# Reordering the block loop of an edge-list kernel and loading its index records on their own

## The chip, the cores and the metric

The kernel runs on one core of one Trainium2 chip. The metric is the device time of one launch in microseconds (us). The engines are named as in the profile: PE (TensorE), DVE (VectorE), ACT (ScalarE), POOL (GpSimd), SP (SyncE, which here only issues DMAs).

## The reference

Four graph layers over the same 3125 nodes and 103125 edges (sorted by target, self-loops last), each added to `x`:

```python
edge_index = jnp.stack([src, dst])
h = jnp.maximum(_layernorm(x, axis=-1), 0.0)
x = x + _L0_gnn_ref(h, edge_index, ...)               # attention over the incoming edges of each node, 4 heads
x = x + _L1_gnn_ref(h, edge_index, edge_type_9, ...)  # sum over edges, with an embedding per edge type, then a GRU cell
x = x + _L2_gnn_ref(h, edge_index, ...)               # degree-normed sum over edges with two batch norms
x = x + _L3_gnn_ref(h, edge_index, ...)               # mean over edges, twice
```

(`h` is normed anew ahead of each.) The attention layer:

```python
e = jax.nn.leaky_relu(alpha_src[src] + alpha_dst[dst], NEG_SLOPE)
emax = jax.ops.segment_max(e, dst, num_segments=n)
ee = jnp.exp(e - emax[dst])
denom = jax.ops.segment_sum(ee, dst, num_segments=n)
msg = h[src] * (ee / (denom[dst] + SM_EPS))[:, :, None]
out = jax.ops.segment_sum(msg, dst, num_segments=n).reshape(n, OUT) + bias
```

## The kernel before, in words

After a short phase that computes the edge records and a table of the projected nodes in DRAM, `phase_edges` runs one loop over 25 blocks of 128 target nodes (`NB`). It does two things at once. First, it counts the edges between all pairs of nodes: a block has 8 count tiles (`BC`, 16 targets each) of 128x392, each the sum of five products of one-hot matrices. Second, it does the attention of the block's 128 nodes in 4 groups (`BA`) of 32 nodes with up to 1152 edges each. The last block has only 2 groups and 4 count tiles. The three later layers are products with the count matrix and come after the loop (from 1302 us on in the trace of before).

The order on each engine is written out by hand in a function `body(b, i, hb, k, first, last)` per engine; `i` is the half of the double buffers. Semaphores tie the engines together. One block, b, takes these steps (line numbers of the profile):

- SP: `load_records` (L411) loads block b+1's records: per group two register loads of the window's position (`reg_load`), then 4 DMAs, `arec` (source index and type, L421), `dst_in` (target, L422) and two `crec` (for the counts, L424). All of them count on one semaphore, `rec_in`. After them, in the same queue, come the stores of the count tiles (L444, L445) and of the transposed tiles (`store_turned`, L456).
- POOL: 9 indirect gathers per group (L509), 36 per block, from the table into `slot[i]`, of 128 rows each. POOL works one block ahead: the gathers of block b+1's group g first wait until `message` of block b-1's group g has read the same slots.
- DVE: `onehots(b, j)` (L883, L884; 5 of each) makes the one-hot matrices of count tile j; `maximum(b, g)` (L889) reduces the scores of a group; `new_shifts` (L900 to L912), `logits` (L919 to L925), `weigh` (L931, two halves) and `merge` (L938, L940) belong to the softmax of block b-1; `prepare` (L867, L869) makes the target mask `dmask` of block b+1, `types` (L876) its edge types.
- ACT: `evacuate(b, j)` (L685 to L687) copies count tile j out of PSUM in f32 and bf16 and counts overflow; it waits until the stores of tile j-2 have left the staging buffer (`stored`). `take_turned` (L694) copies the transposed tile, `widen(b, g)` (L701) widens the gathered score column of group g for PE, `turn_outside` (L708) makes `outside`, `exponents` (L712 to L716) the exponentials, `take_masks` (L721) copies the transposed mask `emask`.
- PE: `count(b, j)` (L562), `turn(b, j)` (L570, transposes tile j from its bf16 copy), `scores(b, i, hb, g)` (L581, L582: 18 products into three PSUM banks, after `widen`), `expand` (L588), `message(b-1, g)` (L597), `turn_masks` (L604, into the same three banks), `top_by_node` (L609).

The stored-wait on ACT, for instance, is this line of `evacuate`:

```python
need(act, stored[s], at(k, IN_PASS["stored"], (b * (BC // 2) + j // 2) * 32))
```

Of the kernel before, what the change touches and what calls it, by code (L numbers as in the profile page):

```python
# [14 lines left out]
P = 128  # L15
N, D, E = 3125, 128, 103125
# [10 lines left out]
NA = S // GA  # L27
TA = 9
# [27 lines left out]
def gnn_program(nc, t, out):  # L56
    ctx = ExitStack()
    with ctx:
# [244 lines left out]
        def phase_edges():  # L303
# [12 lines left out]
            rec_in = [sem(f"l_rec_in{i}") for i in range(2)]  # L316
            gathered = [[sem(f"l_gathered{i}_{g}") for g in range(BA)] for i in range(2)]
# [4 lines left out]
            REC_ALL = 16 * (2 * BA + BC)  # L322
            REC_LAST = 16 * (2 * LASTA + LASTC)
            IN_PASS = {"rec0": (NB // 2) * REC_ALL + REC_LAST, "rec1": (NB // 2) * REC_ALL, "stored": NC_ // 2 * 32,
# [51 lines left out]
            with nc.Block() as block:  # L376
                @block.sync
                def _(sp):
# [33 lines left out]

                    def load_records(b, i, n=BA):

                        for g in range(n):
# [5 lines left out]
                            sp.dma_start(arec[i][:, g, :, :], att_rec[bass.ds(e0, WA), :].rearrange("(p t) k -> p t k", p=P)).then_inc(rec_in[i], 16)  # L421
# [4 lines left out]
                    def run(k):  # L426
                        def body(b, i, hb, k, first=False, last=False):
                            if not last:
                                if not first:
# [28 lines left out]
                        if k is not None:  # L458
                            sp.wait_ge(passes_ready, k + 1)
                            sp.sem_inc(sp_step, 1)  # L460
                        load_records(0, 0)
# [11 lines left out]
                def _(pool):  # L473
# [47 lines left out]
                def _(pe):  # L521
# [31 lines left out]
                    def run(k):  # L553
# [57 lines left out]
                        def body(b, i, hb, k, first=False, last=False):  # L611
# [9 lines left out]
                            turn(b, 1)  # L621
                            if last:
                                for g in range(BA):
                                    message(b - 1, 1 - i, g)
                                count(b, 3)
                                turn(b, 2)
# [7 lines left out]
                            count(b, 3)  # L634
                            turn(b, 2)
# [938 lines left out]
```

## Time and profile before

| | us |
|---|---|
| median of 3 runs (1987.28 to 1992.39) | 1991.84 |
| the profiled execution | 1986.52 |
| its span, first to last instruction | 1984.8 |
| busy: PE | 1375.2 |
| busy: DVE | 1060.4 |
| busy: POOL | 897.7 |
| busy: ACT | 710.3 |

The busy times are sums over the whole span; the block loop fills it only from 87 to 1299 us, and POOL's gathers lie in that part alone. The mean granted clock of TensorE is 0.845 of full speed. An engine is idle in front of an instruction until its releaser is done; the page names it in brackets.

### The profile page before, as it was taken

The numbers are of one execution on the slowest core, as the hardware profiler recorded it, in microseconds if no ns is written. First come the engines' busy times: TensorE is split into PE (matmuls) and PEld (weight loads), VectorE is DVE, ScalarE is ACT, GpSimd is POOL, SyncE is SP. The second block draws the span as 40 slices with busy tenths as digits, with TensorE's granted clock in tenths as the row PEclk, the third lists the DMA queues.
The fourth block names the chain that finished last, engine by engine and source line by source line (L and its number), as shares of the span: only waits on it lengthen the run. The fifth ranks groups of instructions, "written<-read, shape, count | busy, mean of one in ns | idle before, by whom it ended". The sixth has DMA issues, their size and how long they took to land. (4 is left out here: it accounts for less than half of the span.)

```text
span 1984.8 us, 29886 instructions
## 1 busy us (share of the span) xinstructions
PE 1375.2 (69%) x8773; PEld 912.9 (46%) x8773; DVE 1060.4 (53%) x3264; ACT 710.3 (36%) x1449; POOL 897.7 (45%) x917
## 2 busy tenths in 40 slices
PE   2056677766667666666777777626999499499896
PEld 2035555555555555555555555513433344344443
DVE  6356666667666666666767677565004510620402
ACT  4044444444444444444444444406742300300000
POOL 2277777777777777777777777210000000000000
PEclk9578888888888888888888888867988799799898
DMA  5245555445444555554544445303520154154452
GB/s 137 64 103 126 124 124 124 123 123 126 124 123 125 130 130 134 130 130 124 124 122 123 122 124 127 87 2 130 196 72 0 65 174 158 65 179 154 162 197 70
DMA packets 238104, 237.09 MB, mean 119 GB/s; under 512 B 147528, under 2 KB 206789, under 8 KB 237901
## 3 DMA queue, kind: packets, MB, share of 16 engines
q1 hardware_dynamic: 209699, 176.60, 29.6%
q0 software_dynamic: 28352, 59.86, 14.0%
q8 instruction: 24, 0.39, 0.1%
q14 instruction: 29, 0.24, 0.0%
HBM read 152.49 MB, written 83.85 MB: 119 GB/s over the span
## 5 line engine op out<-in xcount | busy, mean ns | idle before, releaser
L509 POOL DMA_INDIRECT arena<-table,arena x882 | 860.1, 975 | 338.5 <-issue 263.4
L581 PE MATMUL psum<-ident,arena 128*128 128x128 f32 x882 | 262.8, 389 | 331.1 <-ACT arena L701 331.1
L1068 PE MATMUL psum<-arena 128*128 128x512 bf16 (+2 forms) x2100 | 407.3, 355 | 13.7 <-issue 13.1
L581 PEld LDWEIGHTS psum<-ident,arena 128*128 128x128 f32 x882 | 177.4, 201 | 382.3 <-ACT arena L701 284.3
L884 DVE TENSOR_SCALAR arena<-arena 128x392 bf16<-128x392 int16 x980 | 326.3, 333 | 0.0
L685 ACT ACTIVATE arena<-psum 128x392 f32<-128x392 f32 x196 | 98.4, 502 | 631.4 <-PE psum L562 518.9
L1068 PEld LDWEIGHTS psum<-arena 128*128 (+2 forms) x2100 | 186.2, 98 | 228.1 <-issue 21.1
L889 DVE TENSOR_REDUCE arena<-psum 128x1 f32<-128x1152 f32 x98 | 132.8, 1356 | 244.2 <-PE psum L582 241.0
L883 DVE TENSOR_SCALAR arena<-arena 128x128 bf16<-128x128 int16 x980 | 248.4, 253 | 4.3 <-PE psum L562 3.9
L582 PE MATMUL psum<-arena 128*128 128x128 bf16 x882 | 248.0, 291 | 0.0
L562 PE MATMUL psum<-arena 128*128 128x392 bf16 x980 | 232.4, 376 | 0.0
L597 PE MATMUL psum<-arena 128*32 128x141 f32 x1764 | 216.7, 298 | 9.3 <-DVE arena L931 9.3
L597 PEld LDWEIGHTS psum<-arena 128*32 128x32 f32 x1764 | 180.1, 116 | 40.6 <-DVE arena L931 9.5
L931 DVE TENSOR_TENSOR arena<-arena,psum 128x2304 f32<-128x2304 f32 x49 | 124.9, 2550 | 93.2 <-ACT arena L716 93.2
L570 PE MATMUL psum<-identb,arena 128*98 128x128 bf16 x784 | 80.9, 229 | 87.5 <-ACT arena L694 86.8
L562 PEld LDWEIGHTS psum<-arena 128*128 128x128 bf16 x980 | 102.5, 116 | 73.4 <-issue 39.4
L570 PEld LDWEIGHTS psum<-identb,arena 128*98 128x98 bf16 x784 | 71.7, 132 | 126.4 <-ACT arena L687 105.8
L582 PEld LDWEIGHTS psum<-arena 128*128 128x128 bf16 x882 | 126.1, 143 | 0.0
L701 ACT ACTIVATE arena<-arena 128x1152 f32<-128x1152 f32 x98 | 117.4, 1198 | 22.1 <-DMA arena<-table,arena 22.1
L694 ACT ACTIVATE arena<-psum 98x512 bf16<-98x512 bf16 x196 | 120.8, 616 | 0.0
L687 ACT ACTIVATE arena<-psum,marks 128x392 bf16<-128x392 f32 x196 | 117.8, 601 | 0.0
L1539 DVE TENSOR_SCALAR arena<-psum 128x512 f32<-128x512 f32 x6 | 3.8, 685 | 182.2 <-PE psum L1095 182.2
(258 smaller groups left out, 1306.8 us busy)
## 6 DMA issues: line engine op xcount, KB each, us to landing
count<-arena SPq DMA_DIRECT2D x196, 196.0 KB
arena<-turned SPq DMA_DIRECT2D x48, 784.0 KB, 4.3
arena<-count SPq DMA_DIRECT2D x48, 784.0 KB, 4.3
count<-arena SPq DMA_DIRECT2D x196, 98.0 KB
turned<-arena SPq DMA_DIRECT2D x24, 784.0 KB
arena<-table,arena POOLq DMA_INDIRECT x882
arena<-dst_rec SPq DMA_DIRECT2D x98, 72.0 KB
arena<-cnt_rec SPq DMA_DIRECT2D x196, 5.0 KB
```

What stands on the lines that cost most here:

```text
L509: gp.indirect_dma_start(slot[i][:, g * TA + t_, 0:HC], None, table, bass.IndirectOffsetOnAxis(arec[i].bitcast(I32)[:, g, t_, 0:1], 0)).the ...
L562: last = pt.matmul(psum[:, s, 0:R], A[s][:, t_, :], B[s][:, t_, :], start=t_ == 0 and k is None, stop=t_ == TC - 1)
L570: last = pt.transpose(psum[0:TB, 2, :].bitcast(BF16)[:, q * P:(q + 1) * P], stage16[s][:, q * TB:(q + 1) * TB], identb[:, :])
L581: pt.matmul(o, wide_logit[g % 2][:, t_, :], ident[:, :], is_transpose=True, start=True, stop=False)
L582: last = pt.matmul(o, not_in[:, g, :], outside[i][:, t_, :], start=False, stop=True)
L597: last = pt.matmul(psum[GA * g:GA * g + GA, 6, 0:SW], emask[:, t_, GA * g:GA * g + GA], slot[i][:, g * TA + t_, :], start=t_ == 0, stop=t_ ...
L694: a.activation(turned_st[i].rearrange("p (q k) w -> p k q w", q=Q)[:, :, :, j * GC:(j + 1) * GC], psum[0:TB, 2, :].bitcast(BF16)[:, 0:TK * ...
L883: v.tensor_scalar(A[s][:, t_, :], iotaK, key[i][:, j, t_:t_ + 1], None, ALU.is_equal)
L884: last = v.tensor_scalar(B[s][:, t_, :], iotaR, crec[i][:, j, t_, 1:2], None, ALU.is_equal)
L889: v.tensor_reduce(top[:, g:g + 1], psum_flat[:, 3 * CW:3 * CW + WA], AX.X, ALU.max).then_inc(maxed, 1)
L931: v.tensor_tensor(rows, rows, psum[:, 7, 292 + s0 * H:292 + s1 * H].rearrange("p (s h) -> p s h", h=H).unsqueeze(3).to_broadcast([P, 2 * T ...
L1068: ins = pt.matmul(psum[:, c, 0:cw], part_of(part), ring[i][0:rows, c0:c0 + cw], start=first and part == 0, stop=last and part == 2)
```

## The change

It writes the steps of the loop body in another order on PE, ACT and DVE, and splits the record loads of SP. The `arec` DMAs (source indices) of a block leave `load_records` for a function `load_indices` with a register load of its own per group and a semaphore of their own, `idx_in`. POOL's gathers and DVE's `types` wait on `idx_in`; `prepare` still waits on `rec_in`. SP calls `load_indices(b + 1)` when the gathers of block b-1 have landed, and only after it waits for `hot` and loads the rest. The diff, cut to what the order and the waits consist of:

```diff
+                    def load_indices(b, i, n=BA):
+
+                        for g in range(n):
+                            sp.reg_load(att_regs, wins[0:1, bass.ds(b * (4 * BA) + 4 * g, 2)])
+                            e0 = sp.snap(att_regs.lo, min_val=0, max_val=E)
+                            sp.dma_start(arec[i][:, g, :, :], att_rec[bass.ds(e0, WA), :].rearrange("(p t) k -> p t k", p=P)).then_inc(idx_in[i], 16)
...
-                            sp.dma_start(arec[i][:, g, :, :], att_rec[bass.ds(e0, WA), :].rearrange("(p t) k -> p t k", p=P)).then_inc(rec_in[i], 16)
...
+                                if not first:
+                                    for g in range(BA):
+                                        sp.wait_ge(gathered[1 - i][g], (hb + i) * (TA * 16))
+                                        sp.sem_inc(sp_step, 1)
+                                load_indices(b + 1, 1 - i, groups)
                                 if not first:
                                     sp.wait_ge(hot, at(k, NC_, b * BC))
                                     sp.sem_inc(sp_step, 1)
-                                    sp.wait_ge(scored, at(k, NA, b * BA))
-                                    sp.sem_inc(sp_step, 1)
-                                load_records(b + 1, 1 - i, LASTA if isinstance(b, int) and b == NB - 2 else BA)
+                                load_records(b + 1, 1 - i, groups)
...
-                            pool.wait_ge(rec_in[i], at(k, IN_PASS[f"rec{i}"], hb * REC_ALL + (REC_LAST if last else REC_ALL)))
+                            pool.wait_ge(idx_in[i], at(k, IN_PASS[f"idx{i}"], hb * 16 * BA + 16 * (LASTA if last else BA)))
...
+                            if g == 3:
+                                pe.wait_ge(emask_out, at(k, NB, b + 1))
                             pe.wait_ge(spread_out, at(k, NA, b * BA + g + 1))
...
                             count(b, 2)
                             turn(b, 1)
+                            if not first:
+                                message(b - 1, 1 - i, 0)
+                                message(b - 1, 1 - i, 1)
+                            count(b, 3)
+                            turn(b, 2)
+                            if not first:
+                                message(b - 1, 1 - i, 2)
+                                message(b - 1, 1 - i, 3)
...
-                            count(b, 3)
-                            turn(b, 2)
                             scores(b, i, hb, 2)
-                            if not first:
-                                message(b - 1, 1 - i, 0)
-                                message(b - 1, 1 - i, 1)
                             count(b, 4)
                             turn(b, 3)
-                            if not first:
-                                message(b - 1, 1 - i, 2)
-                                message(b - 1, 1 - i, 3)
+                            turn_masks(b, i, 3)
                             count(b, 5)
...
-                            turn_masks(b, i, BA)
                             top_by_node(b)
...
+                            widen(b, i, hb, 1)
                             evacuate(b, 1)
                             take_turned(b, i, hb, 0)
-                            widen(b, i, hb, 1)
+                            if not first:
+                                exponents(b - 1, 1 - i)
                             evacuate(b, 2)
                             take_turned(b, i, hb, 1)
-                            if not first:
-                                exponents(b - 1, 1 - i)
+                            if not last:
+                                widen(b, i, hb, 2)
                             evacuate(b, 3)
                             take_turned(b, i, hb, 2)
...
-                            for j in range(4, BC):
-                                evacuate(b, j)
-                                take_turned(b, i, hb, j - 1)
-                                if j == 5:
-                                    widen(b, i, hb, 3)
-                                    turn_outside(b + 1, 1 - i)
+                            evacuate(b, 4)
+                            take_turned(b, i, hb, 3)
                             take_masks(b)
+                            widen(b, i, hb, 3)
+                            evacuate(b, 5)
+                            take_turned(b, i, hb, 4)
+                            turn_outside(b + 1, 1 - i)
+                            evacuate(b, 6)
+                            take_turned(b, i, hb, 5)
                             widen(b + 1, 1 - i, hb + i, 0)
+                            evacuate(b, 7)
+                            take_turned(b, i, hb, 6)
```

On DVE `new_shifts(b-1)` goes ahead of `onehots(b, 1)`, `logits` ahead of `onehots(b, 2)`, `weigh(b-1, 0)` ahead of `onehots(b, 3)` and `weigh(b-1, 1)` ahead of `onehots(b, 4)`; `prepare(b+1)` goes from behind `maximum(b, 2)` to ahead of `onehots(b, 5)`, and `merge(b-1)` from behind to ahead of `onehots(b, 6)`.

PE in the loop, from count tile 2 on, before (L562 count, L570 turn, L597 two messages at a time, L581 and L582 scores of group 2):

```order
L562 MATMUL psum<-arena 128x392 x5
L570 MATMUL psum<-identb,arena 98x128 x4
L556 REGISTER_ALU
L562 MATMUL psum<-arena 128x392 x5
L570 MATMUL psum<-identb,arena 98x128 x4
L577 REGISTER_ALU
L581 MATMUL psum<-ident,arena 128x128
L582 MATMUL psum<-arena 128x128
...
L592 ISA
L597 MATMUL psum<-arena 32x141 x18
```

and after the change (L576 count, L584 turn, L613 messages, L597 and L598 scores):

```order
L576 MATMUL psum<-arena 128x392 x5
L584 MATMUL psum<-identb,arena 98x128 x4
L608 ISA
L613 MATMUL psum<-arena 32x141 x18
L570 REGISTER_ALU
L576 MATMUL psum<-arena 128x392 x5
L584 MATMUL psum<-identb,arena 98x128 x4
L608 REGISTER_ALU
L613 MATMUL psum<-arena 32x141 x18
L593 REGISTER_ALU
L597 MATMUL psum<-ident,arena 128x128
L598 MATMUL psum<-arena 128x128
```

The messages of block b-1 have moved from behind the scores of group 2 to ahead of them, the first pair even ahead of count tile 3.

ACT in the loop, count tiles 4 and 5, before (L685 to L687 evacuate, L694 take_turned, L701 widen of group 3, L708 turn_outside):

```order
L687 ACTIVATE arena,ovf<-psum,marks 128x392
L694 ACTIVATE arena<-psum 98x4x8x16
L682 REGISTER_ALU
L685 ACTIVATE arena<-psum 128x392
L686 ACTIVATE arena<-psum 128x392
L687 ISA
L687 ACTIVATE arena,ovf<-psum,marks 128x392
L694 ACTIVATE arena<-psum 98x4x8x16
L701 ACTIVATE arena<-arena 128x1152
L706 REGISTER_ALU
L334 ISA
L708 ACTIVATE arena<-arena 128x1152
```

and after (L697 to L699 evacuate, L706 take_turned, L733 take_masks, L713 widen of group 3, L720 turn_outside):

```order
L699 ACTIVATE arena,ovf<-psum,marks 128x392
L706 ACTIVATE arena<-psum 98x4x8x16
L731 REGISTER_ALU
L335 REGISTER_ALU
L733 ACTIVATE arena<-psum 128x1152
L713 ACTIVATE arena<-arena 128x1152
L694 REGISTER_ALU
L697 ACTIVATE arena<-psum 128x392
L698 ACTIVATE arena<-psum 128x392
L699 ISA
L699 ACTIVATE arena,ovf<-psum,marks 128x392
L706 ACTIVATE arena<-psum 98x4x8x16
```

The masks and the widened scores of group 3 now stand between the evacuations of tiles 4 and 5.

SP at the start of the loop body, before (one of four groups, which follow each other, then the first store, L444):

```order
L416 ISA
L416 TENSOR_LOAD wins
L417 ISA
L417 TENSOR_LOAD wins
L418 ISA
L421 DMA arena<-att_rec 128x18
L422 DMA arena<-dst_rec 32x1152
L424 ISA
L424 DMA arena<-cnt_rec 128x10
```

and after (the index group, four times, and then the record group, four times):

```order
L417 ISA
L417 TENSOR_LOAD wins
L418 ISA
L419 DMA arena<-att_rec 128x18
...
L424 TENSOR_LOAD wins
L425 ISA
L425 TENSOR_LOAD wins
L426 ISA
L429 DMA arena<-dst_rec 32x1152
L431 ISA
L431 DMA arena<-cnt_rec 128x10
```

The two register loads of the record group have stayed, and four single ones have come in front of them, so a block has 12 register loads instead of 8 ahead of its first store.

## Rows read from the trace of the kernel before

**Rows 1.** the page, costliest groups: the gathers; busy us, mean ns, idle us before and its releaser.

```profile
L509 POOL DMA_INDIRECT arena<-table,arena x882 | 860.1, 975 | 338.5 <-issue 263.4
```

**Rows 2.** view of who waited for whom: us in total, times, longest.

```profile
ACT arena L685 <- DMA count<-arena: 106.9, 18, 7.6
...
POOL arena L509 <- PE psum L597: 44.4, 19, 4.3
```

**Rows 3.** timeline of POOL, its first and its last gather; start us, us, [idle before].

```profile
87.08 0.97 POOL L509 DMA_INDIRECT arena<-table,arena  x1 [28.84 <-DMA arena<-cnt_rec]
...
1255.88 0.94 POOL L509 DMA_INDIRECT arena<-table,arena  x1 [0.30 <-issue]
```

**Rows 4.** timeline of ACT over one block of the loop.

```profile
722.56 0.52 ACT L685 ACTIVATE arena<-psum 128x392 f32<-128x392 f32 x1
...
724.36 1.19 ACT L721 ACTIVATE arena<-psum 128x1152 f32<-128x1152 f32 x1
...
725.37 1.23 ACT L701 ACTIVATE arena<-arena 128x1152 f32<-128x1152 f32 x1
...
742.31 0.50 ACT L685 ACTIVATE arena<-psum 128x392 f32<-128x392 f32 x1 [5.48 <-DMA count<-arena]
...
770.08 0.52 ACT L685 ACTIVATE arena<-psum 128x392 f32<-128x392 f32 x1
```

**Rows 5.** timeline of the DMA issues of SP in that block.

```profile
724.80 0.33 SPq L445 DMA_DIRECT2D count<-arena  x1
...
727.44 0.35 SPq L421 DMA_DIRECT2D arena<-att_rec  x1
...
739.83 0.35 SPq L444 DMA_DIRECT2D count<-arena  x1
```

**Rows 6.** timeline of PE in that block.

```profile
744.40 0.40 PE L570 MATMUL psum<-identb,arena 128*98 128x128 bf16 x4 [2.34 <-ACT arena L694]
...
747.71 0.48 PE L581 MATMUL psum<-ident,arena 128*128 128x128 f32 x1 [2.91 <-ACT arena L701]
...
750.64 4.08 PE L597 MATMUL psum<-arena 128*32 128x141 f32 x36
...
754.66 1.00 PE L562 MATMUL psum<-arena 128*128 128x392 bf16 x5
...
755.81 4.08 PE L597 MATMUL psum<-arena 128*32 128x141 f32 x36
```

**Rows 7.** timeline of DVE in the block ahead of it.

```profile
702.00 2.55 DVE L931 TENSOR_TENSOR arena<-arena,psum 128x2304 f32<-128x2304 f32 x1
...
704.47 0.25 DVE L883 TENSOR_SCALAR arena<-arena 128x128 bf16<-128x128 int16 x1
...
706.44 1.35 DVE L889 TENSOR_REDUCE arena<-psum 128x1 f32<-128x1152 f32 x1
...
707.81 2.33 DVE L869 TENSOR_SCALAR arena<-arena 128x1152 f32<-128x1152 int16 x1
```

**Rows 8.** timeline at the start of the loop: SP, then DVE, then ACT.

```profile
73.22 0.39 SPq L421 DMA_DIRECT2D arena<-att_rec  x1
...
84.21 0.85 SPq L424 DMA_DIRECT2D arena<-cnt_rec  x2
...
86.35 0.33 SPq L421 DMA_DIRECT2D arena<-att_rec  x1
...
75.75 0.14 DVE L861 MEMSET nb<- 128x100 f32 x1 [5.45 <-DMA table<-nb]
...
100.13 1.16 ACT L701 ACTIVATE arena<-arena 128x1152 f32<-128x1152 f32 x1 [10.15 <-DMA arena<-table,arena]
```

**Rows 9.** timeline at the end of the loop: ACT, then DVE.

```profile
1261.45 1.18 ACT L701 ACTIVATE arena<-arena 128x1152 f32<-128x1152 f32 x1
...
1283.72 0.16 DVE L900 TENSOR_TENSOR arena<-psum,asd 128x4 f32<-128x4 f32 x1 [1.64 <-PE psum L609]
...
1298.61 0.30 DVE L940 TENSOR_TENSOR nb<-nb,psum 128x141 f32<-128x141 f32 x1
```

More of the change, by code:

```diff
@@ L316, in phase_edges @@
             rec_in = [sem(f"l_rec_in{i}") for i in range(2)]
+            idx_in = [sem(f"l_idx_in{i}") for i in range(2)]
             gathered = [[sem(f"l_gathered{i}_{g}") for g in range(BA)] for i in range(2)]
@@ L428, in body @@
                             if not last:
+                                groups = LASTA if isinstance(b, int) and b == NB - 2 else BA
+                                if not first:
[3 more added lines that the diff above has]
+                                load_indices(b + 1, 1 - i, groups)
                                 if not first:
@@ L460, in run @@
                             sp.sem_inc(sp_step, 1)
+                            sp.wait_ge(gather_reset, k)
+                            sp.sem_inc(sp_step, 1)
+                        load_indices(0, 0)
                         load_records(0, 0)
@@ L727, in body @@
                                 take_turned(b - 1, 1 - i, prev_hb, BC - 1)
+                            widen(b, i, hb, 1)
                             evacuate(b, 1)
                             take_turned(b, i, hb, 0)
-                            widen(b, i, hb, 1)
+                            if not first:
+                                exponents(b - 1, 1 - i)
                             evacuate(b, 2)
                             take_turned(b, i, hb, 1)
-                            if not first:
-                                exponents(b - 1, 1 - i)
+                            if not last:
+                                widen(b, i, hb, 2)
                             evacuate(b, 3)
                             take_turned(b, i, hb, 2)
-                            if not last:
-                                widen(b, i, hb, 2)
                             if last:
@@ L944, in body @@
                             next_hb = hb + i
-                            onehots(b, i, 1)
                             if not first:
                                 new_shifts(b - 1)
+                            onehots(b, i, 1)
                             maximum(b, 0)
+                            if not first:
+                                logits(b - 1, 1 - i)
                             onehots(b, i, 2)
                             if not first:
-                                logits(b - 1, 1 - i)
+                                weigh(b - 1, 1 - i, 0)
                             onehots(b, i, 3)
@@ L954, in body @@
                             if not first:
-                                weigh(b - 1, 1 - i, 0)
+                                weigh(b - 1, 1 - i, 1)
                             if last:
-                                weigh(b - 1, 1 - i, 1)
                                 pick_top(b, LASTA)
@@ L965, in body @@
                             onehots(b, i, 4)
-                            if not first:
-                                weigh(b - 1, 1 - i, 1)
+                            half = isinstance(b, int) and b == NB - 2
+                            prepare(b + 1, 1 - i, next_hb, LASTA if half else BA, LASTC if half else BC)
                             onehots(b, i, 5)
                             maximum(b, 2)
-                            half = isinstance(b, int) and b == NB - 2
-                            prepare(b + 1, 1 - i, next_hb, LASTA if half else BA, LASTC if half else BC)
-                            onehots(b, i, 6)
                             if not first:
                                 merge(b - 1)
-                            types(b + 1, 1 - i, LASTA if half else BA)
+                            onehots(b, i, 6)
+                            types(b + 1, 1 - i, next_hb, LASTA if half else BA)
                             onehots(b, i, 7)
```

15 lines of the change are left out of this document (6 added, 9 removed).

## The prediction

> **What bounds the kernel now.** I read the page first: POOL is busy for 860 us with 882 gathers, and between them it is idle for 263 us that wait for nothing but the next issue [rows 1]. So a gather costs (860.1 + 263.4) / 882 = 1.274 us of POOL, and a block of 36 costs 45.9 us, whatever the others do. Then the view of who waits for whom: POOL waits 19 times, 44.4 us in all, for PE L597, the messages that free its slots [rows 2]. All gathers lie between 87.1 and 1256.8 us [rows 3]. 1123.5 us of these 1169.7 are issue, and most of the rest is that wait. The loop is therefore nearly a chain of gathers already, but something paces it a little slower than POOL.
>
> The timeline of one block shows what. From the evacuation of tile 7 to the same one a block later it is 770.08 - 722.56 = 47.5 us, 1.6 more than POOL's 45.9 [rows 4]. The reader is to see two parts. From tile 7 (722.56) to tile 2 of the next block (742.31) it is 19.75 us, and this row's releaser is a DMA of the count stores [rows 4]. SP issued its last store at 724.80, then loaded the records from 727.44 on, and only at 739.83 could it issue the store of tile 0 that frees the staging buffer [rows 5]. That wait is the nearest in 18 blocks, 106.9 us with the time in which ACT had nothing to do anyway [rows 2]. The second part, 27.8 us from tile 2 to tile 7, is PE and ACT in turns: transposes that wait 2.34 us for ACT, scores that wait 2.91 us for `widen` [rows 6]. So before, a ring SP, ACT, PE of 47.5 us paces the loop, and POOL fits itself to it.
>
> **The change part by part.** *SP.* The stores now have four more register loads in front of them per block; the DMAs are as many as before. Their price alone isn't in the trace. From the end of the last DMA of a record group (84.21 + 0.85) to the first of the next (86.35) it is 1.29 us for two loads and the address [rows 8], so one costs between 0.65 (they follow each other) and 1.29 (they overlap). I take 0.65, the even split that the row suggests, and 0.3 us for the four waits on gathers, long fulfilled: 4 x 0.65 + 0.3 = 2.9 us, and the first part grows from 19.75 to 22.65. The upper bound is 25.2.
>
> The Trainium skill speaks against this edit too: "DMA: Bandwidth & Descriptors", section "Latency and other measured facts", gives a register load from memory (`tensor_load`) a floor of about 600 ns. By that the part would grow by 4 x 0.6 = 2.4 us plus the waits, and be 22.45; no run here shows a load alone, but half of the 1.29 us agrees.
>
> *PE and ACT from tile 2 to tile 7, new order*, from the start of tile 2's evacuation, with the durations of before. The transposes of tile 2 start at 2.1 (744.40 against 742.31), the second pair of messages behind them takes 4.1 [rows 6]: 6.3. Here, not behind `widen`, follow the scores of group 2, since `widen` of group 2 stands behind tile 2's evacuation and is long done: 2.9 us (747.71 to 750.64) [rows 6], 9.2. The maximum takes 1.35 [rows 7], 10.6; the nine mask transposes, half as many products as a scores call, are bounded by 1.15 (I take that), 11.7. ACT copies the masks (1.0, 724.36 to 725.37 [rows 4]) and widens group 3 (1.2 with its handover), so scores of group 3 start at 14.0 and end at 16.9; in between PE has counts and transposes of 1.15 each (754.66 to 755.81 [rows 6]), all hidden. Count of tile 6, 17.9; its evacuation with a `take_turned` 1.8 (722.56 to 724.36 [rows 4]), 19.9; `widen` of the next block's group 0, 1.05, 21.0, and tile 7's evacuation starts. DVE has to do between two maxima two `onehots` of 1.97 each (704.47 to 706.44) and `prepare` of 2.33 [rows 7], 6.3 us in all ahead of 9.2, so it is covered; if DVE came to them over 3 us late, everything behind would be late by what is over. So 27.8 becomes 21.0: the removed time is the wait for `widen` and for ACT ahead of two scores calls. With the messages at the slower rate (5.3) it is 22.2.
>
> *The ring* is then 22.65 + 21.0 = 43.7 us, with both upper bounds 25.2 + 22.2 = 47.4. It was 47.5. POOL's 45.9 lies between, nearer the top of that range, but above the likely value: **the gathers become the bound**.
>
> *POOL's wait.* With POOL at its own pace, group 1 of block b has landed 25 us behind POOL's start of the block. ACT and PE need `widen` 1.2, scores 2.9, a count and a transpose 1.15, and DVE has `weigh` (2.5 [rows 7]) ready at about 31; the first message is done some 35 us behind the start, and POOL asks for it at 45.9. Before, it stood behind the scores of group 2 (landed at 36.5), which left it nothing. So the wait goes: 44.4 us less the 19 x 0.3 that lies before any gather = 38.6 us.
>
> *The start.* POOL's first gather waits until 87.08 for all records [rows 3], whose last pair of DMAs starts at 84.21 [rows 8], so the second of them (84.65) is 2.4 us from landing. With the index records alone: the first DMA at 72.6 (73.22 less a load), three more at 1.2 us each, the last at 76.2, landed at 78.6; the table, which POOL needs too, is there at 75.75 [rows 8]. **8.5 us** earlier. If a load costs 1.29, the last is at 77.8: 6.9 us. The other records come later (about 89 instead of 86 us), but the first `widen` waits for its gathers anyway (100.13 before [rows 8], then about 91.7); `prepare`, `turn_outside` and `widen` in a row make it 93 or so, and group 1's gathers, 11.5 us behind, swallow that.
>
> *The end.* From the last gather (1256.8) to the last merge (1298.9) it is 42.1 us [rows 3, 9]. `widen` of the last group was at 1261.45, 4.6 us late, and new_shifts 22.3 behind it [rows 9]. Now it is at once behind the landing, which takes 1.6 us (the ninth gather ends at 87.1 + 9 x 1.27 = 98.5, `widen` starts at 100.13 [rows 3, 8]). Behind it, on the new order: 1.2 + 2.9 + 1.15 to the transposes; but the first half of `weigh` is done only at 5.9 (`widen` 1.05, an evacuation with its transposed tile 1.8, the exponents 0.5, `weigh` 2.5), before which no message starts. Messages 4.1, count and transposes 1.15, messages 4.1 and 0.7 more for the lower clock, masks and top 1.3, merge 0.5: new_shifts at 17.7. The 15.2 us behind that stay [rows 9]. 1.6 + 17.7 + 15.2 = 34.5: 7.6 us less.
>
> *The sum.* 38.6 + 8.5 + 7.6 = 54.7 us, against the profiled execution 1986.5 - 54.7 = 1931.8. The three runs have their median 5.3 us above it, and to them I forecast 1991.8 - 54.7 = **1937 us**. What lies behind the loop is untouched.
>
> **The rivals.**
> - *SP's stores pace the loop, at 46 to 48 us a block.* The bounds of the loads and of the messages allow it, up to 47.4. For it: the ring already runs over SP, and the change puts more in front of the stores. Against: it takes both bounds at once, or DVE 3 us late. At 46.8 a block, 0.9 x 23 = 21 us are given back: 1958. From 45.9 on it decides.
> - *No change*: start and end gain their 16 us, and a ring of 48.6, 0.7 longer than the old mean of 47.9 (POOL's 45.9 and its 44.4 us over 23 blocks), gives them back: 1990.
> - *Slower: the index loads ahead of the stores.* If an index group costs what a whole record group does (727.44 to 739.83 are four of them, 3.1 us each [rows 5]), SP's part grows by 4 x (3.1 - 0.4) = 10.8 us, and the ring is 51.6: (51.6 - 47.9) x 23 = 85 us lost, 16 gained: 2061. It decides from a ring of 48.6 on, which takes 1.9 us for each index load instead of 0.65. Against it: 1.29 us for two loads.
> - *The gain is the steady part alone* (the records at the start and the drain hide what moved): 1953. Its time lies within the range.
>
> **How the numbers follow.** The gathers as the bound: 0.70 with 1937 (its own range 1929 to 1946, from the 1.6 us of the start, about 4 us of the drain and the spread of the runs); steady part alone 0.05; stores pacing 0.14; no change 0.03; slower 0.08. The range 1927 to 1960 takes in the first three, and leaves out the rest of the pacing case beyond 47, no change and slower, about 0.2 with what is above or below for other reasons. A measurement of this kernel tells 0.3%, 6 us, from no change: faster 0.89, same 0.03, slower 0.08.
>
> **What the profile would show.** If right: POOL's wait for the messages is gone or under 10 us, its first gather starts near 78.6 and its last near 1208; `widen` waits for gathers (DMA) in most blocks, which it hardly did; the period of the blocks is 45.9 us; ACT's evacuation of tile 2 may still have the stores as releaser, but from tile 7 to tile 2 it is near 23 to 24 us and from tile 2 to tile 7 stretched to fill the rest. If SP paces, the two parts sum to over 46, `widen` doesn't wait for DMAs, and POOL still waits for messages. The forecast is wrong at its root if the time of a gather grows with the denser work of DVE, since all hangs on 1.274 us.

## The result and the profile after

The changed kernel takes 1927.32 us (median of 4, 1925.81 to 1929.98) against 1990.55 us (4 runs, 1987.28 to 1992.39): a ratio of 0.9686, 95% interval 0.9668 to 0.9704. The forecast was 1937 us.

The page after. L523 are the gathers (L509 before), L713 is `widen` (L701), q14 a queue of instruction loads:

```profile
span 1926.2 us, 30127 instructions
...
q14 instruction: 80, 0.66, 0.1%
...
L523 POOL DMA_INDIRECT arena<-table,arena x882 | 858.3, 973 | 288.8 <-issue 264.9
...
L713 ACT ACTIVATE arena<-arena 128x1152 f32<-128x1152 f32 x98 | 115.1, 1174 | 153.1 <-DMA arena<-table,arena 153.1
```

The gathers cost what they cost before (973 ns against 975, [rows 1]), so the denser work of DVE did not stretch them. POOL's idle time in front of them is 288.8 instead of 338.5 us, and its wait for the messages has shrunk to 3.7 us, in 12 waits (the view of line L523), from 44.4 us in 19 [rows 2]. `widen` now waits 153.1 us for gathers (22.1 before), the sign that they pace. The first and the last gather:

```profile
78.52 0.97 POOL L523 DMA_INDIRECT arena<-table,arena  x1 [20.21 <-DMA arena<-att_rec]
...
1204.45 0.94 POOL L523 DMA_INDIRECT arena<-table,arena  x1 [0.30 <-issue]
```

They answer to [rows 3]: the first starts at 78.52 instead of 87.08, the last ends at 1205.39 instead of 1256.82. ACT over one block:

```profile
737.76 0.52 ACT L697 ACTIVATE arena<-psum 128x392 f32<-128x392 f32 x1
...
747.34 1.16 ACT L713 ACTIVATE arena<-arena 128x1152 f32<-128x1152 f32 x1 [4.68 <-DMA arena<-table,arena]
...
759.72 0.50 ACT L697 ACTIVATE arena<-psum 128x392 f32<-128x392 f32 x1 [8.83 <-DMA count<-arena]
...
782.78 1.16 ACT L713 ACTIVATE arena<-arena 128x1152 f32<-128x1152 f32 x1 [5.12 <-DMA arena<-table,arena]
...
783.85 0.48 ACT L697 ACTIVATE arena<-psum 128x392 f32<-128x392 f32 x1
```

From tile 7 (737.76) to tile 2 (759.72) it is 22.0 us, from tile 2 to tile 7 (783.85) 24.1, of which 5.12 are a wait of `widen` for the gathers of the next block's group 0 (the row of 782.78). In [rows 4] the same `widen` did not wait. PE behind tile 2 (L584 transposes, L613 messages, L620 masks, L597 scores of group 3):

```profile
761.80 0.40 PE L584 MATMUL psum<-identb,arena 128*98 128x128 bf16 x4 [3.23 <-ACT arena L706]
...
762.13 4.08 PE L613 MATMUL psum<-arena 128*32 128x141 f32 x36
...
769.34 1.20 PE L620 MATMUL psum<-ident,arena 128*128 128x128 f32 x9 [0.40 <-DVE arena L906]
...
772.96 0.33 PE L597 MATMUL psum<-ident,arena 128*128 128x128 f32 x1 [1.36 <-ACT arena L713]
```

The walk of the prediction gave 2.1, then 10.6 and 14.0 us behind 759.72 for the transposes, the masks and the scores of group 3; here they are at 2.1, 9.6 and 13.2. The difference is the scores of group 2 in between: they took 1.6 us (766.13 to 767.73) instead of the 2.9 taken. The granted clock differs: before, PE had stood idle for 2.91 us in front of them [rows 6], and in their 2.9 us the clock was 0.53 of full speed, near the lower of its two levels (1.2 GHz); now they follow the messages without a gap, at 1.00 (2.4 GHz). The prediction did not count this gain.

The DMA issues of SP over two blocks. SP's loop body holds two blocks; it branches back to its start right behind the first row, and doesn't between the two stretches (L456 store, L419 indices, L429 targets, L455 store):

```profile
693.11 0.33 SPq L456 DMA_DIRECT2D count<-arena  x1
...
698.31 4.32 SPq L419 DMA_DIRECT2D arena<-att_rec  x4
...
704.14 0.35 SPq L429 DMA_DIRECT2D arena<-dst_rec  x1
...
706.87 0.33 SPq L429 DMA_DIRECT2D arena<-dst_rec  x1
...
713.98 0.35 SPq L455 DMA_DIRECT2D count<-arena  x1
...
740.36 0.33 SPq L456 DMA_DIRECT2D count<-arena  x1
...
742.10 3.73 SPq L419 DMA_DIRECT2D arena<-att_rec  x4
...
747.29 0.33 SPq L429 DMA_DIRECT2D arena<-dst_rec  x1
...
757.11 0.36 SPq L455 DMA_DIRECT2D count<-arena  x1
```

From the end of SP's last store to the start of the store of tile 0 it is 20.5 us in the first stretch (behind the branch back) and 16.4 in the second; it was 14.7 before [rows 5]. And the end of the loop:

```profile
1207.58 1.16 ACT L713 ACTIVATE arena<-arena 128x1152 f32<-128x1152 f32 x1 [4.38 <-DMA arena<-table,arena]
...
1224.84 0.16 DVE L917 TENSOR_TENSOR arena<-psum,asd 128x4 f32<-128x4 f32 x1 [0.62 <-PE psum L625]
...
1239.73 0.30 DVE L957 TENSOR_TENSOR nb<-nb,psum 128x141 f32<-128x141 f32 x1
```

The last merge ends at 1240.0 instead of 1298.9 [rows 9]; from there to the end of the span it is 686.2 us, before 685.9. So all of the gain lies ahead of that merge.

### The profile page after: what moved, and what is told of

It is laid out like the page before. It is cut to its first block and busy times, and to the rows that moved or that the text cites. A ratio compares the mean times of both kernels' runs of the same rounds, so it can differ in the third digit from the quotient of the medians.

```text
span 1926.2 us, 30127 instructions
## 1 busy us (share of the span) xinstructions
PE 1334.2 (69%) x8725; PEld 894.7 (46%) x8773; DVE 1062.3 (55%) x3264; ACT 708.7 (37%) x1449; POOL 895.9 (47%) x917
## 5 line engine op out<-in xcount | busy, mean ns | idle before, releaser
L523 POOL DMA_INDIRECT arena<-table,arena x882 | 858.3, 973 | 288.8 <-issue 264.9
L597 PE MATMUL psum<-ident,arena 128*128 128x128 f32 x882 | 214.7, 337 | 241.2 <-ACT arena L713 233.7
L597 PEld LDWEIGHTS psum<-ident,arena 128*128 128x128 f32 x882 | 151.1, 171 | 279.8 <-ACT arena L713 190.6
L697 ACT ACTIVATE arena<-psum 128x392 f32<-128x392 f32 x196 | 97.8, 499 | 435.9 <-DMA count<-arena 239.6
L613 PE MATMUL psum<-arena 128*32 128x141 f32 x1764 | 240.5, 320 | 15.1 <-DVE arena L948 14.8
L613 PEld LDWEIGHTS psum<-arena 128*32 128x32 f32 x1764 | 194.0, 125 | 53.8 <-DVE arena L948 17.2
L576 PE MATMUL psum<-arena 128*128 128x392 bf16 x980 | 215.1, 355 | 0.0
L598 PE MATMUL psum<-arena 128*128 128x128 bf16 x882 | 200.5, 254 | 0.0
L584 PE MATMUL psum<-identb,arena 128*98 128x128 bf16 x784 | 82.2, 231 | 140.8 <-ACT arena L706 140.1
L713 ACT ACTIVATE arena<-arena 128x1152 f32<-128x1152 f32 x98 | 115.1, 1174 | 153.1 <-DMA arena<-table,arena 153.1
L584 PEld LDWEIGHTS psum<-identb,arena 128*98 128x98 bf16 x784 | 72.5, 134 | 177.6 <-ACT arena L699 158.3
L576 PEld LDWEIGHTS psum<-arena 128*128 128x128 bf16 x980 | 96.8, 108 | 58.0 <-issue 19.6
L706 ACT ACTIVATE arena<-psum 98x512 bf16<-98x512 bf16 x196 | 120.9, 617 | 0.0
L699 ACT ACTIVATE arena<-psum,marks 128x392 bf16<-128x392 f32 x196 | 117.9, 601 | 0.0
L598 PEld LDWEIGHTS psum<-arena 128*128 128x128 bf16 x882 | 111.6, 127 | 0.0
```

The lines of the kernel that those rows point to most:

```text
L523: gp.indirect_dma_start(slot[i][:, g * TA + t_, 0:HC], None, table, bass.IndirectOffsetOnAxis(arec[i].bitcast(I32)[:, g, t_, 0:1], 0)).the ...
L576: last = pt.matmul(psum[:, s, 0:R], A[s][:, t_, :], B[s][:, t_, :], start=t_ == 0 and k is None, stop=t_ == TC - 1)
L584: last = pt.transpose(psum[0:TB, 2, :].bitcast(BF16)[:, q * P:(q + 1) * P], stage16[s][:, q * TB:(q + 1) * TB], identb[:, :])
L597: pt.matmul(o, wide_logit[g % 2][:, t_, :], ident[:, :], is_transpose=True, start=True, stop=False)
L598: last = pt.matmul(o, not_in[:, g, :], outside[i][:, t_, :], start=False, stop=True)
L613: last = pt.matmul(psum[GA * g:GA * g + GA, 6, 0:SW], emask[:, t_, GA * g:GA * g + GA], slot[i][:, g * TA + t_, :], start=t_ == 0, stop=t_ ...
```

## The experiments

The table sets out all kernels. Period is the mean distance of the evacuations of tile 7 over blocks 3 to 21, read from ACT's timeline (for the changed kernel (1108.41 - 277.13) / 18). The two parts are means over 18 blocks: SP's part, from tile 7 to tile 2, for odd and even blocks apart, since the loop has two blocks in its body and branches back behind the even ones; and PE's part, from tile 2 to tile 7. A part is called odd or even by the block of its tile 7, so the even ones have the branch back in them. The kernels with 8 of 9 gathers leave one edge in nine out of the attention, so they serve as probes only.

| kernel | us | ratio to before | period | SP's part odd, even | PE's part |
|---|---|---|---|---|---|
| before | 1990.6 | 1 | 48.0 | 19.9, 20.2 | 28.0 |
| changed | 1927.3 | 0.969 | 46.2 | 22.4, 25.9 | 22.0 |
| order only | 1935.4 | 0.975 | 45.9 | 20.0, 20.4 | 25.8 |
| split only | 2064.0 | 1.039 | 52.2 | 22.4, 25.9 | 28.0 |
| before, stores first | 1951.2 | 0.982 | 46.4 | 18.5, 18.1 | 28.1 |
| changed, stores first | 1923.8 | 0.969 | 45.9 | 15.9, 15.9 | 30.0 |
| messages only | 2044.9 | 1.029 | 50.7 | 19.9, 20.3 | 30.6 |
| `widen` only | 1942.1 | 0.977 | 46.3 | 20.1, 20.5 | 26.0 |
| before, 8 of 9 gathers | 1975.6 | 0.994 | 47.8 | 19.6, 20.3 | 27.9 |
| changed, 8 of 9 | 1891.1 | 0.951 | 45.7 | 22.6, 25.9 | 21.4 |
| changed, stores first, 8 of 9 | 1864.3 | 0.938 | 44.1 | 11.4, 14.7 | 31.1 |
| changed, trimmed SP | 1932.8 | 0.973 | 46.0 | 20.0, 20.2 | 25.9 |
| trimmed SP, 8 of 9 | 1809.1 | 0.911 | 41.0 | 19.6, 20.2 | 21.1 |
| changed, group 0 first | 1927.5 | 0.970 | 46.2 | 22.2, 25.6 | 22.2 |

The times of the first two rows come from other runs than the rest. Beside the experiments, the kernel before had medians of 1986.3 to 1986.7 us, and each ratio is to those runs; so it is the ratios that are to be compared.

**The order and the split, each alone.** Order only puts the index load back:

```diff
+ sp.dma_start(arec[i][:, g, :, :], ...).then_inc(rec_in[i], 16)   # in load_records again
- load_indices(b + 1, 1 - i, groups)
- pool.wait_ge(idx_in[i], ...)
+ pool.wait_ge(rec_in[i], ...)
```

> The new order on PE, ACT and DVE, with the index records loaded together with the others as before (8 register loads a block, POOL waits for all records). Theory A (the order removes the steady wait, the split only moves the start): the first gather is back at 87.1 us, the period of the blocks stays 45.9 us, the time is 1927.3 + 8.5 = 1936 us. Rival B (POOL needs the early index records in the loop): POOL waits for DMAs in the blocks, period over 47 us, 1960 us or more.

Measured 1935.4 us, the first gather at 86.86, the period 45.9. Split only takes the changed kernel and puts the old bodies of PE, ACT and DVE back, for instance on PE:

```diff
-                            if g == 3:
-                                pe.wait_ge(emask_out, at(k, NB, b + 1))
...
-                            if not first:
-                                message(b - 1, 1 - i, 0)
-                                message(b - 1, 1 - i, 1)
                             count(b, 3)
                             turn(b, 2)
                             scores(b, i, hb, 2)
+                            if not first:
+                                message(b - 1, 1 - i, 0)
+                                message(b - 1, 1 - i, 1)
```

> The old order on PE, ACT and DVE, with the index records on their own. Theory A (before, a ring SP, ACT, PE paces the loop): SP's part from tile 7 to tile 2 becomes 22 to 26 us as in the changed kernel (20 before), the part from tile 2 to tile 7 stays 27.8, so the period is 50 to 53 us and the time about 1990 + 22 x 3.9 - 8.5 = 2068 us (2030 to 2100). Rival B: it gains in the loop too, 1950 to 1980.

Measured 2064.0 us, interval of the ratio 1.0370 to 1.0405. POOL's wait in the view of waits (us in total, times, longest) is three times that of [rows 2]:

```profile
POOL arena L523 <- PE psum L611: 133.2, 21, 9.3
```

It comes with a period of 52.2 us, 4.2 more than before. SP's part has grown by 2.5 us in the odd blocks and 5.7 in the even ones, 4.1 on average, so in the old order what stands ahead of the stores costs what it pushes; the 2.5 us are the loads and waits put there, the rest comes with the branch back (below). In the new order most of it is hidden. The order alone carries the gain in the loop. The split brings the first gather 8.3 us forward and gives a little back in the loop: the profiled spans of order only and the changed kernel are 5.7 us apart, and the periods are 45.9 and 46.2.

**Which ring paced the kernel before.** Stores first only moves the call of `load_records` behind the stores of tiles 0 and 1:

```diff
-                            if not last:
-                                ...
-                                load_records(b + 1, 1 - i, ...)
                                 if j == 1 and not first:
                                     store_turned(b - 1, 1 - i)
+                                if j == 1 and not last:
+                                    ...
+                                    load_records(b + 1, 1 - i, ...)
```

> The kernel before, with the records of the next block loaded behind the stores of count tiles 0 and 1 instead of ahead of them. Theory A (SP is part of the ring): evacuation of tile 2 starts when count 2 is done, 1.4 us earlier in the block shown (740.9 instead of 742.31); period 46.1 to 46.5 us, 1950 to 1960. Rival C (SP's stores end last but only tie with PE, which then comes out as slow): 1985 to 1990.

Measured 1951.2 us, period 46.4: moving one call on SP alone brings more than half of the whole gain. With one gather in nine left out of the kernel before (the ninth part of each slot is zeroed once ahead of the loop, and all waits on the gathers count 8):

```diff
-                                for t_ in range(TA):
+                                for t_ in range(TA - 1):
...
-                            act.wait_ge(gathered[i][g], (hb + 1) * (TA * 16))
+                            act.wait_ge(gathered[i][g], (hb + 1) * ((TA - 1) * 16))
```

> The kernel before with 8 of the 9 gathers of each group; the ninth slot holds zeros, so 1 edge in 9 is left out of the attention. POOL needs 5.1 us less a block. Theory A (the ring SP, ACT, PE paces, not POOL): the period stays 47.5 to 48 us, POOL waits 7 us a block for messages, and the time falls only by the start (a group lands 1.3 us sooner) and a little at the end: 1980 to 1988 us. Rival G (POOL paced before too): 1990 - 120 = 1870 us.

Measured 1975.6 us, somewhat below the range, but the period hardly moves (47.8), and what POOL is relieved of it waits for:

```profile
POOL arena L509 <- PE psum L597: 147.4, 21, 9.5
```

147.4 us instead of 44.4 [rows 2]. POOL did not pace the kernel before.

**Which part of the new order does it.** Messages only and `widen` only, each in the kernel before:

```diff
  count(b, 2); turn(b, 1)                       # PE, the added calls; each has left its old place
+ message(b - 1, 1 - i, 0); message(b - 1, 1 - i, 1)
  count(b, 3); turn(b, 2)
+ message(b - 1, 1 - i, 2); message(b - 1, 1 - i, 3)
  scores(b, i, hb, 2)
```

```diff
+ widen(b, i, hb, 1)                            # ACT, likewise
  evacuate(b, 1)
...
  take_turned(b, i, hb, 3)
+ widen(b, i, hb, 3)
  evacuate(b, 5)
...
+ widen(b + 1, 1 - i, hb + i, 0)
  evacuate(b, 7)
```

> The kernel before, with only the messages on PE moved to their new places (first pair ahead of count tile 3, second ahead of the scores of group 2). Theory A (the ring paces, POOL's wait is its echo): weigh, which the messages need, is as late as before, so PE stands still in front of the first pair; the part from tile 2 to tile 7 becomes 29.4 instead of 27.8 us, and the time about 1990 + 37 = 2027 us. Rival E (the messages freed POOL, that was the pace): 1945 to 1955 us.

> The kernel before, with only widen moved ahead of the evacuations on ACT (groups 1, 2, 3 and the next block's 0). Theory A: the waits of the scores for widen go, tile 2 to tile 7 takes 24 us instead of 27.8, with SP's 19.8 the ring is 43.8 us, and the gathers pace at 45.9: 1950 us (1945 to 1958). Rival E (without earlier messages POOL goes on waiting): 1980 or more.

Messages only is slower, 2044.9 us (ratio 1.0269 to 1.0304), and by more than expected (PE's part is 30.6 us, not 29.4), although it does what POOL seemed to wait for. In its view of waits (L927 is `weigh`):

```profile
PE psum L597 <- DVE arena L927: 177.1, 25, 8.9
...
POOL arena L509 <- PE psum L597: 98.2, 22, 5.6
```

The messages stand earlier in PE's order, but `weigh` isn't there yet: PE waits for it in front of them, 177.1 us in 25 blocks, and the ring grows. POOL waits more than before, 98.2 us. `widen` only takes 1942.1 us, 3 us below its range, and its page has

```profile
L509 POOL DMA_INDIRECT arena<-table,arena x882 | 856.5, 971 | 304.1 <-issue 264.3
```

304.1 us of idle time instead of 338.5. With this one edit the period is 46.3, 0.4 above the pace of the gathers; the messages, the exponents and the masks may add some us more (order only has 1935.4), but the intervals of the two ratios overlap, 0.9747 to 0.9789 and 0.9729 to 0.9761.

**How much room the changed kernel has.** In the changed kernel the records, not the indices, go behind the stores (below); then one gather in nine is left out as above, without and with that:

```diff
                                 load_indices(b + 1, 1 - i, groups)
-                                ...
-                                load_records(b + 1, 1 - i, groups)
...
+                                if j == 1 and not last:
+                                    ...
+                                    load_records(b + 1, 1 - i, groups)
```

> The changed kernel, with the records (not the indices) loaded behind the stores of tiles 0 and 1. Theory A (the gathers are the bound now): 1927 us, within 3 us; POOL's period 45.9. Rival D (SP's queue still paces some blocks): up to 20 us faster.

> The changed kernel with 8 of the 9 gathers of each group; the ninth slot holds zeros, so 1 edge in 9 is left out of the attention. POOL then needs 40.8 us a block. Theory A (the ring of the changed kernel lies just below the gathers): SP's part 22 to 26 us plus 21 us, period about 45 us, 1900 to 1915. Rival F (the ring has plenty of room): period 41 us, 1927 - 24 x 5.1 = 1805.

> The same with 8 of 9 gathers, and with the records loaded behind the stores of tiles 0 and 1. Theory A: without SP's 17 to 20 us in front of the stores the ring is about 39 to 40 us and the gathers pace at 40.8: about 1805 to 1820. If the ring is really PE, ACT and DVE: as with the stores behind the records, 1900 or so.

Stores first has the ratio of the changed kernel (0.9669 to 0.9701 against 0.9668 to 0.9704): no gain that the timed runs can tell. (Its profiled period is 45.9 instead of 46.2.) With 8 of 9 gathers the changed kernel takes 1891.1 us, below the 1900 to 1915 expected, at a period of 45.7; POOL would allow 32 x 1.274 = 40.8. In the view of waits ACT's wait for the stores has grown from 239.6 us, and POOL's for the messages from 3.7:

```profile
ACT arena L697 <- DMA count<-arena: 345.9, 23, 18.0
...
POOL arena L523 <- PE psum L613: 88.1, 26, 7.4
```

So the ring of the changed kernel lies at 45.7 us on average, 0.2 below the 45.9 of the gathers. It is two rings in turn: over blocks 6 to 22 of this run the distance of tile 7 is 47.2 us with the branch back in it and 43.8 without. The full changed kernel shows the same pattern, 46.7 (25.75 + 20.93) and 45.5 (22.3 + 23.2): in the blocks with the branch back PE's part is at its shortest and the ring paces, in the others `widen` waits for the gathers. With the stores first and 8 of 9 gathers the period is 44.1, not the 39 to 40 expected. In that kernel (L884 `prepare`, L621 mask transposes, L907 `maximum`, L698 `evacuate`):

```profile
ACT arena L698 <- DMA count<-arena: 302.6, 41, 12.8
...
PE psum L621 <- DVE arena L907: 202.8, 24, 11.7
DVE arena L884 <- DMA arena<-cnt_rec: 185.3, 23, 11.2
```

Two waits could make this ring. The records are loaded later, `prepare` waits 8 us a block for them, and the mask transposes on PE wait for the `maximum` of group 2, which stands behind `prepare` on DVE. And ACT still waits for stores: 222 of the 302.6 us now lie ahead of tile 4, whose staging buffer is freed by the store of tile 2, and that store stands behind the record loads in SP's queue. No run separates the two. With all gathers and the stores first the wait of `prepare` is there too, and hidden:

```profile
DVE arena L884 <- DMA arena<-cnt_rec: 140.9, 24, 13.2
```

**The longer blocks of SP.** Trimmed SP loads the targets with the indices, and both count windows with one register load:

```diff
                             sp.dma_start(arec[i][:, g, :, :], ...).then_inc(idx_in[i], 16)
+                            sp.dma_start(dst_in[i][GA * g:GA * g + GA, :], ...).then_inc(rec_in[i], 16)
...
-                            sp.reg_load(att_regs, wins[0:1, bass.ds(b * (4 * BA) + 4 * g, 2)])
-                            sp.reg_load(cnt_regs, wins[0:1, bass.ds(b * (4 * BA) + 4 * g + 2, 2)])
+                            sp.reg_load(cnt_regs, wins[0:1, bass.ds(b * (4 * BA) + 4 * g + 1, 2)])
```

> The changed kernel with the target records loaded in load_indices and a single register load for both count windows, so 8 register loads a block instead of 12, and the loop body of SP is 24 instructions shorter. Theory A (the gathers pace): no gain in the loop, and the first gather 1.8 us later since three more DMAs stand ahead of the fourth index load: 1929 us. SP's part from tile 7 to tile 2 becomes 20 us in all blocks if the 4 us more in every second block come from the length of SP's loop body, else 20 and 23.5.

> The same with 8 of 9 gathers per group (1 edge in 9 left out), beside the run of the changed kernel with 8 of 9, which took 1891 us at 45.2 us a block. Theory A (there SP's part of 22.5 and 25.9 us and the 21.4 us of PE and ACT make the ring): the ring falls to 41.3 us, 1800 us, if SP's longer blocks go too; to 43.0 us, 1841 us, if they stay. Rival H (a ring of PE, ACT and DVE alone lies near 43.6, as with the stores first): 1860.

SP's loop body is 16 instructions shorter by the trace (272 against 288), not 24. The full kernel gains nothing: 1932.8 us (1928.1 to 1933.6), its profiled loop ends at 1240.2 as that of the changed kernel does; why its timed runs are some us above that isn't settled. But the long blocks are gone, SP's part is 20.0 and 20.2, and the period 46.0. The page and SP's timeline at the branch back:

```profile
q14 instruction: 29, 0.24, 0.0%
```

```profile
692.83 0.33 SPq L454 DMA_DIRECT2D count<-arena  x1
...
694.89 0.35 SPq L419 DMA_DIRECT2D arena<-att_rec  x1
...
696.50 0.34 SPq L419 DMA_DIRECT2D arena<-att_rec  x1
...
707.77 0.36 SPq L453 DMA_DIRECT2D count<-arena  x1
```

From the last store to the first index DMA, over the branch back, it is 1.7 us, where the changed kernel has 4.9. With 8 of 9 gathers the same edit takes 82 us off, 1809.1 instead of 1891.1: period 41.0, the pace of the gathers again, and `widen` waits for them:

```profile
ACT arena L711 <- DMA arena<-table,arena: 120.3, 50, 4.7
```

**An earlier first gather.** One semaphore more for the indices of group 0, so that POOL's first nine gathers needn't wait for the rest:

```diff
-...then_inc(idx_in[i], 16)
+...then_inc(idx_in[i] if g else idx0_in[i], 16)
...
-                            pool.wait_ge(idx_in[i], ...)
+                            pool.wait_ge(idx0_in[i], ...)
...
+                                if g == 1:
+                                    pool.wait_ge(idx_in[i], ...)
```

> The changed kernel with a semaphore of its own for the index records of group 0, so that POOL's first gather waits for one index DMA (and the table, there at about 75.8 us) instead of four. Theory A: the first gather at 76 instead of 78.5 us, all else shifted with it, 2.5 us faster than the changed kernel (1924.8; against the kernel before 0.9673). Rival: the first gather earlier, but widen of group 0 then waits for turn_outside, which needs all records: no change in the loop's end.

Measured 1927.5 us (5 runs), ratio 0.9685 to 0.9714: no gain that this can tell. Its first gather and first `widen` are

```profile
75.74 0.97 POOL L526 DMA_INDIRECT arena<-table,arena  x1 [17.94 <-DMA arena<-att_rec]
...
91.55 1.15 ACT L716 ACTIVATE arena<-arena 128x1152 f32<-128x1152 f32 x1
```

and the changed kernel's `turn_outside` and `widen` are

```profile
91.32 1.16 ACT L720 ACTIVATE arena<-arena 128x1152 bf16<-128x1152 f32 x1 [43.66 <-DVE arena L885]
...
92.39 1.15 ACT L713 ACTIVATE arena<-arena 128x1152 f32<-128x1152 f32 x1
```

The gather is 2.8 us earlier, the first `widen` 0.8: it stands behind `turn_outside`, which needs the other records. The last gather ends at 1204.17 instead of 1205.39, the profiled loop 2.6 us sooner; but the part behind the loop took 688.3 instead of 686.2 us there, so the spans differ by 0.5 only. Whether the loop's 2.6 us would stay isn't shown.

## Why the prediction was right

The direction, the mechanism and the new bound came out as forecast. The size is less of a success: 1927.3 lies 0.3 us inside the lower end of the range, less than the runs spread, and below the 1929 to 1946 given for the gathers as the bound, so that it fell inside is partly luck. Point by point:

- *A ring SP, ACT, PE paces before.* Shown: two edits that leave POOL's work alone (stores first, `widen` only) gain 35 and 45 us, and taking 98 gathers off gains 11.
- *PE's part, 27.8 to 21.0 us.* Where the gathers don't stretch it, it is 21.4 (changed, 8 of 9) and 20.9 (changed, the blocks with the branch back). The walk to 21.0 has a slip of 0.2 (17.9 + 1.8 is 19.7), and sizes in it that partly cancel. In the block whose tile 2 starts at 717.27, behind a branch back, the second pair of messages takes 5.4 us instead of 4.1, PE having been idle for 6.9 us ahead of it and the granted clock being 0.74 in it, and the scores of group 2 take 1.5 instead of 2.9.
- *SP's part, 19.75 to 22.65.* Near in the odd blocks, 22.4. An index group costs 1.13 us, (3.73 - 0.35) / 3, where no branch back stands ahead, and a record group 2.7 (from 704.14 to 706.87) instead of the 3.4 of a group before (its DMAs start at 727.44 and 730.86). Wrong in the even ones: 25.9. The step that failed took SP's part as the same in every block, and had no term for SP's branch back. So the ring was 45.7 us on average rather than 43.7, and the gathers paced by 0.2 us, not by 2; in every second block it was the ring that paced.
- *The start, 8.5 us.* It was 8.56.
- *POOL's wait, 38.6 us.* The stretch of the gathers fell from 1169.7 to 1126.9 us, by 42.9. The term was a little too small. The idle time in front of gathers fell by 338.5 - 28.84 - (288.8 - 20.21) = 41.1 us (28.84 and 20.21 are the waits ahead of the first one), and the gathers' own time by 1.8. Of the 44.4 us for messages 3.7 were left, and 1.9 us more of waits for records went. I took 19 x 0.3 = 5.7 us to come back as plain issue, but issue rose by 1.5 only (263.4 to 264.9), its longest gap falling from 2.0 to 0.3 us: some of it had been waiting too.
- *The end, 7.6 us.* 42.1 became 34.6, 7.5; new_shifts start 17.3 behind the last `widen` (17.7 forecast).
- *The sum.* 8.6 + 42.9 + 7.5 = 59 us, 4.3 more than forecast; the spans differ by 58.6, the medians by 63. The remaining 4 us are within the spread of the runs of the kernel before, 1987.28 to 1992.39. The forecast lies 9.7 us above the measured median: some 4 of them are the gathers' term, and 6 come from adding the 5.3 us by which the median before lay above its profiled run, while the changed kernel's lies 0.6 below.
- *The rival with the slower side* (index loads ahead of the stores): its direction is real in the old order, +78 us with the split only. Its price was not: it took 3.1 us for each index group, and a group costs 1.13; SP's part grew by 4.1 us on average, not by 10.8. What kept the smaller growth from deciding is that PE's part had shrunk.

## What to carry to other kernels

When an engine with a fixed amount of work waits a little in every iteration, look for the ring that it adapts to, and price each of its parts; the wait itself can be an echo, as here, and an edit aimed at it (the messages) made things worse. The queue that issues DMAs belongs to the ring: what stands ahead of a store that frees a buffer can set how long the evacuation behind it waits, and moving the call behind the stores gained 1.8% with one edit. When the bound moves to another engine, take a small part of its work away: that shows how near the next ring lies.

## What the runs showed of the hardware

**A branch back that stalls.** SP's part with the branch back in it took 3.3 to 3.5 us more than the one without in the changed kernel, the split alone, group 0 first, and the changed kernel with 8 of 9 gathers, with and without the stores first. The traces show where. These are SP's instructions of the loop's end (L340) around one branch back, in the changed kernel and in the trimmed one:

```profile
L340 SPq COMPARE_BRANCH  x1: 53/53/53, 693.6 to 693.6; - x1
L340 SPq FUSED_REGOPS  x1: 50/50/50, 696.9 to 696.9; - x1
```

```profile
L340 SPq COMPARE_BRANCH  x1: 45/45/45, 693.3 to 693.3; - x1
L340 SPq FUSED_REGOPS  x1: 50/50/50, 693.6 to 693.6; - x1
```

The next instruction starts 3.3 us behind the branch in the first, 0.2 behind it in the second. In the changed kernel that gap is 2.7 to 3.4 us at all ten branches back, and absent where the loop is left. So it is in every kernel whose loop body on SP has 286 or 288 instructions in the trace; it is 0.2 to 0.3 us in all that have 265 to 272. The queue q14 of instruction loads moves 80 packets or 79 in the former and 28 or 29 in the latter. Between 210 and 1150 us it moves 50 in the changed kernel and none in the kernel before or the trimmed one, and around this branch (690 to 700 us) three:

```profile
q14 instruction: 3, 0.02, 0.8%
```

So the stall goes together with instruction loading behind the taken branch, and with a longer or otherwise placed body; which of the two decides wasn't tried. The Trainium skill has it, in "Runtime: NRT & Kernel Launch", section "Instruction fetch mechanics": a taken branch whose target is outside of the two pages held has to fetch the page first. The runs agree with that as far as packets and stall go together; the size of a page was not measured.

**A register load.** The traces of SP show the loads singly, also that of the kernel before (L416 there, L417 in the changed kernel; ns, shortest, median and longest):

```profile
L416 SPq TENSOR_LOAD <-wins x98: 472/478/1915, 69.2 to 1210.4; - x98
```

```profile
L417 SPq TENSOR_LOAD <-wins x98: 470/476/1930, 69.5 to 1157.2; - x98
```

So the prediction was wrong that the price isn't in the trace: a load alone takes 0.48 us in the median, and with its address arithmetic 0.78 (an index group's 1.13 less the 0.35 of its DMA), where the forecast took 0.65. "DMA: Bandwidth & Descriptors" in the Trainium skill, section "Latency and other measured facts", gives a floor of about 600 ns for the load; the trace differs, most loads here lie below it.
